# Attention with running pieces of maxima: the values block ahead of the scores block in TensorE's step

### What does this kernel compute?

```python
att = jnp.einsum('bhqd,bhkd->bhqk', q, k) / math.sqrt(HD)
att = jnp.where(mask[None, None, :, :], -jnp.inf, att)      # causal
att = jax.nn.softmax(att, axis=-1)
y = jnp.einsum('bhqk,bhkd->bhqd', att, v)
```

### Which lines change?

TensorE's order within a step: item, values, second item, scores of the next step, in place of item, scores, second item, values. All waits, buffers and the other engines' code stay.

```diff
                     items = side_items(i, b, last, s)
                     for item in items[:1]:
                         side(*item)
-                    if s + 1 < NS:
-                        scores(i, b, s + 1)
-                    elif not (last and b == 1):
-                        scores(i + b, 1 - b, 0)
-                    for item in items[1:]:
-                        side(*item)
                     for n in values_at(s):
                         if n >= 0:
                             values(i, b, n)
                         elif not (isinstance(i, int) and i == 0 and b == 0):
                             values(i - 1 + b, 1 - b, NS + n)
+                    for item in items[1:]:
+                        side(*item)
+                    if s + 1 < NS:
+                        scores(i, b, s + 1)
+                    elif not (last and b == 1):
+                        scores(i + b, 1 - b, 0)
```

### What did one profiled run look like?

One profiled execution on the slowest core, in us unless ns is written; L12 is line 12 of the kernel. 1 busy time (PEld: TensorE's weight loads), 2 busy tenths in 40 slices (PEclk: granted clock), 3 DMA queues, 4 the chain that ended last, 5 costly groups with the idle time before them and its releaser, 6 DMA issues.

```text
span 1312.9 us, 27144 instructions
## 1 busy us (share of the span) xinstructions
PE 1184.9 (90%) x8598; PEld 542.5 (41%) x8599; DVE 696.8 (53%) x1180; ACT 468.2 (36%) x886; POOL 355.7 (27%) x504
## 2 busy tenths in 40 slices
PE   2989798898898898999999778999999999999998
PEld 2544233333333332355344334544454544544443
DVE  5335798999999995567851012322232222226372
ACT  1111387787788788334100001222222222211010
POOL 1000122222222222100247732232222322217460
PEclk9999799999999999999999989999999999999999
DMA  8233323123122120431000057878887689747460
GB/s 213 73 97 91 73 47 66 37 45 64 36 56 53 36 55 2 163 119 41 0 1 1 1 194 265 259 244 259 285 281 247 192 310 315 252 106 227 149 192 32
DMA packets 87891, 170.07 MB, mean 130 GB/s; under 512 B 17172, under 2 KB 19732, under 8 KB 87844
## 3 DMA queue, kind: packets, MB, share of 16 engines
q1 hardware_dynamic: 54708, 99.43, 25.5%
q0 software_dynamic: 14880, 42.04, 11.3%
q10 hardware_dynamic: 18256, 27.96, 6.5%
HBM read 225.13 MB, written 41.50 MB: 203 GB/s over the span
## 4 chain that ended last, share of the span: by engine, by line
PE 50%; DVE 17%; issue 10%; POOL 7%; DMA 7%; SPq 4%; ACT 2%; ACTq 1%; DVEq 0%; POOLq 0%
PE PS L1112 10%; DVE maxes L1183 6%; PE PS L905 6%; PE PS L951 5%; PE PS L1128 5%; PE PS L1081 5%; POOL slot_tokens L669 5%; DVE max_low L1185 5%; PE PS L1001 4%; PE PS L1064 4%; PE PS L844 3%; PE PS L1099 3%; DMA ring<-in_L_ffn_wu_dram 3%; POOL ring L697 2%; PE PS L929 2%
## 5 line engine op out<-in xcount | busy, mean ns | idle before, releaser
L749 ACT ACTIVATE att<-PS 128x512 f32<-128x512 f32 x576 | 312.5, 594 | 91.0 <-PE PS L929 85.4
L1183 DVE TENSOR_REDUCE maxes<-PS 128x2 f32<-128x128 f32 (+7 forms) x256 | 186.7, 748 | 30.1 <-PE PS L849 29.8
L951 PE MATMUL PS<-att,v_head 128*32 128x256 f32 (+1 forms) x2560 | 179.1, 370 | 0.9 <-POOL att L611 0.9
L1064 PE MATMUL PS<-XN,att 128*128 128x512 f16 x768 | 169.0, 382 | 3.8 <-DVE w_att L1454 2.9
L844 PE MATMUL PS<-att 48*128 48x512 f16 (+7 forms) x768 | 127.5, 329 | 48.2 <-DVE max_low L1185 24.2
L1185 DVE TENSOR_REDUCE max_low<-PS 128x2 f32<-128x1024 f32 x128 | 154.8, 1209 | 11.1 <-PE PS L844 10.9
L1442 DVE TENSOR_TENSOR w_att<-w_att,PS 128x128 f32<-128x128 f32 x96 | 27.6, 288 | 203.1 <-ACT w_att L801 203.1
L796 ACT ACTIVATE w_att<-PS 128x512 f32<-128x512 f32 x96 | 57.2, 597 | 196.4 <-PE PS L1099 196.4
L611 POOL TENSOR_SCALAR_AFFINE_SELECT att<-att 128x512 f32<-128x512 f32 (+1 forms) x96 | 75.1, 789 | 161.6 <-ACT att L749 160.4
L929 PE MATMUL PS<-att 50*128 50x512 f16 (+1 forms) x640 | 112.5, 364 | 4.8 <-ACT att L749 2.6
L1064 PEld LDWEIGHTS PS<-XN,att 128*128 128x128 f16 x768 | 75.1, 98 | 97.1 <-DVE w_att L1454 3.7
(11 more groups left out here) (145 smaller groups left out, 1217.2 us busy)
## 6 DMA issues: line engine op xcount, KB each, us to landing
ring<-in_L_ffn_wg_dram SPq DMA_DIRECT2D x96, 256.0 KB
ring<-in_L_ffn_wu_dram SPq DMA_DIRECT2D x96, 256.0 KB
ring<-in_L_ffn_wd_dram SPq DMA_DIRECT2D x96, 256.0 KB
XT<-in_L_ffn_wg_dram SPq DMA_DIRECT2D x96, 256.0 KB
XT<-in_L_ffn_wu_dram SPq DMA_DIRECT2D x96, 256.0 KB
XT<-in_L_ffn_wd_dram SPq DMA_DIRECT2D x96, 256.0 KB
slot_y<-w_att ACTq DMA_DIRECT2D x192, 128.0 KB
att<-q_stacks SPq DMA_DIRECT2D x64, 192.0 KB, 3.8
```

The source lines that it names most:

```text
L749: act.activation(probs[:, n0 % RING, u * BANK:(u + 1) * BANK], bank((2 * n0 + u) % EXP_BANKS), ACT.Exp, scale=HD ** -0.5 / QK_SCALE ** 2). ...
L951: mm = pe.matmul(PS[32 * r:32 * r + 32, at:at + qn], v_head[b][:, kt, :], probs[:, (NS * b + s) % RING, a:a + qn], start=s in (0, NS0), st ...
L1064: mm = pe.matmul(bank(2 * (n % 2) + k), shared_w[:, 2 * k + w, C * s + c, at:at + P], v[:, c, tokens], start=(c == 0 and w == 0 and v is x ...
L1183: dve.reduce_max(maxes[b][:, :, t], src, AXX).then_inc(side_read, 1)
```

### How long did it take before?

| what | us |
|---|---|
| median of 3 runs | 1318.25 (1314.83 to 1322.08) |
| profiled execution, own time | 1314.7 |
| its span | 1312.9 |
| TensorE busy | 1184.9 |
| VectorE busy | 696.8 |
| ScalarE busy | 468.2 |
| GpSimd busy | 355.7 |
| exponentials (L749), first to last start | 147.0 to 531.5 |

### What was expected?

In attention (150 to 530 us) no engine is full, but TensorE (337.63 of 380 us) and VectorE (334.78) are close and take turns. The trade sums to zero; 0.4 us lost in sixteen groups gives 1318 + 6 = 1324 us, range 1311 to 1342.

### Faster or slower?

New time over old: 1.0119, so slower.

The kernel after takes 1334.4 us in the median of 10 runs (1328.4 to 1340.15), the kernel before 1317.9 us on the same chips (10 runs, 1313.21 to 1324.6). The ratio is 1.0119, 95% interval 1.0092 to 1.0146: slower by 16.5 us of the medians. The forecast was 1324 us.

The account below looks back on a forecast made before the run.

Parts of the forecast that it names:

- the trade of scores and values sums to zero at first order: Attention steps: in the 7 of 18 with two pieces one gap grows, the next shrinks equally; VectorE absorbs it, net zero.
- the second piece of step 5 slips, at 0.4 us a group: Attention, step 5: second piece at 351.4 to 351.5, its reduction from 351.34 to about 351.8; VectorE loses 0.4 us.
- the values of step 3 were to stand 0.3 us for their mask: Attention: values ready at about 350.55 wait an estimated 0.3 us for GpSimd's diagonal mask, delaying the second piece.
- the first mask to be half of a merged row of 1.68 us for two: GpSimd in attention: two masks start at 349.95, 1.68 us together, so the first ends near 350.79.
- The way to the other side: Attention: values cover TensorE's waits better than scores; a third of 24.2 us goes, 1310 us; faster by over 0.5%: chance 0.18.
- TensorE's waits for reductions at 24.2 us: Attention stage: TensorE stands 24.2 us because a piece may only be written once the piece two before was reduced.

### Why was the prediction right on the direction and too small by ten microseconds?

The change made the kernel slower by 16.5 us (1317.9 to 1334.4, ratio 1.0119), inside the range of 1311 to 1342. The forecast was 6 us.

**Main cause.** Behind the change, the second piece of maxima in a step waits in TensorE's queue behind the values, which hold it up 0.57 us, where only the scores stood between the two pieces, 0.23 us where nothing waits. That delays VectorE, which is nearly full (334.78 of 380 us). And it changes the idle time of TensorE ahead of step 8 of a group, from 1.36 us in one piece to 0.34 and 1.15 us, so that its clock falls to half in six groups of 16 where it fell in one. The first costs 0.53 us a group, 8.0 us in all, the second 7.4. With the second piece alone put back ahead of the values, and the values still ahead of the scores, the kernel took 1317.25 us, no different from before (ratio 0.9996, 0.9969 to 1.0024).

**That the trade of scores and values sums to zero at first order.** This nearly held for the scores: with them behind the values and the second piece in its old place, a group took 0.14 us more. It was not so for the second piece: the forecast said that VectorE absorbs the longer gap, and then named one place where it does not. The trace showed three second items that come late, 0.21 to 0.24 us in step 5, 0.13 in step 15 and 0.05 in step 12, and 0.08 us more behind the values of two steps in step 3. A group at full clock went from 24.19 to 24.72 us; over 15 groups that is 8.0 us. That this is near the 6 us of the forecast is luck: one place, taken at nearly twice its size, stood for five small ones.

**That the second piece of step 5 slips, at 0.4 us a group.** The place was right, the size was 0.21 to 0.24 us. The part of it that was put down to GpSimd was wrong: the values of step 3 were to stand 0.3 us for their mask. In the trace after the change they started 0.27 us behind their piece, where other values start 0.24 us behind one of that size; TensorE's matmuls waited 0.6 us for masks in the whole of attention. The forecast took the first mask to be half of a merged row of 1.68 us for two. The two are unlike: in the trace before, the first takes 0.64 us and the second, of 1024 columns, 1.09, so that the first was done at 350.59 and not at 350.79. The wait shrank to 0.03 us, and the 0.57 us of the values alone made the slip.

**What the forecast left out: the clock.** It took every duration at full clock. After the change six groups instead of one hold a stretch of 3.4 us at 1.2 GHz, within about 1 us behind the place where TensorE stood 0.34 and then 1.15 us with 0.6 us of work between; each costs 1.47 us, 7.4 us for the five more. Two runs show that the idle time is a cause and not a companion. With the idle 1.15 us partly filled by values computed twice, the falls were gone and the kernel took 1322.76 us. With the same extra matmuls behind the idle time they were back, and it took 1344.08 us. Which of the two, the second idle time or the longer group, turned one fall into six is not shown by a run of its own. The mean clock of all 12 listed executions of the kernel after lay at 0.968 to 0.974, that of the kernel before, run beside the experiments, at 0.972 to 0.980. The Trainium skill, "TensorE: Matmul & The Clock Gate", section "What's actually happening", says that the engine's default is the throttled state and that activity releases it; this trace agrees, as the falls follow the idle times and go with them.

**The way to the other side**, that old values cover the waits for VectorE and ScalarE better than scores did, gave nothing that the time shows. The forecast put TensorE's waits for reductions at 24.2 us, which left out 10.0 more for those of the other kind; most of the 24.2 was the one wait of 1.36 us ahead of step 8 in each group. With the values ahead of the scores and the second piece restored, that wait was 0.74 us, yet a group was no shorter (24.33 us against 24.19) and the time was that of before, within 0.3%. And it was not late scores that cost the time: with them in their old place and only the second item moved, the kernel took 1342.78 us.

What stays open: 2.9 us by which the span grew outside attention, where the trace after the change has 27.3 us at 1.2 GHz behind attention and the trace before 20.5, with the same code; and why the falls came in six of the groups and not in all, as the idle times are the same in each. They lie 51.2 us apart (once 75), two groups 50.9 us.

### What carries over to other kernels?

In an engine's queue that feeds a second, nearly full engine, look at what stands ahead of each feeding instruction, and count from the moment its buffer comes free; values in place of scores there, 0.57 us for 0.23, cost 8 us here, though the sum of work per step was the same. Idle times of TensorE can cost more through the clock than in themselves: compare the granted clock by stretch, and where there is a wait, try to place any work that is ready in it. A merged row of two instructions is not two halves.

### What did the runs show of the hardware?

- More work made the kernel faster: 8 extra matmul records in the wait of each of the 16 groups took 0.65% off the kernel after, by the two ratios to the kernel before.
- A fall of the clock that follows an idle stretch of about 1.2 us, in a stream busy for 22 of 25 us, had not been expected. In one profiled execution of each, the kernel before with 1.36 us idle in one piece ahead of step 8 had one fall in attention, that after with 0.34 and 1.15 us six, that with 0.37 and 1.37 us (only the second item moved) ten, that with 0.34 and 0.47 us (values computed twice in the wait) none, and the two with 0.74 us (second piece ahead of the values) none.
- In the trace after the change values start 0.31 us behind a piece of 512 columns (330.70 to 331.01), scores 0.22 us behind such a piece (332.65 to 332.87). Values use the array in four column tiles, pieces and scores in two row tiles. The Trainium skill, "TensorEngine Tiling (Array Packing)", section "Key Properties", says that changing the tiling mode drains the engine; the 0.09 us agree with that, though no run tested it.
